# Keys of a cross-attention made in the feed-forward before it, and a Gram matrix made during a gather

## The edit

The bank's transposes and its product move into the gather block of the first layer's expert feed-forward (new `gram_tensor`, `gram_scalar`, ahead of the norm's work on their engines). All key blocks of "l2x" move into "l1f": TensorE makes them between the up and the down products, ScalarE adds the bias, and the transposed context is loaded for them into two buffers, a second time. Buffers of e2 are laid out anew so that the results survive.

```diff
@@ the gather block of experts()
             def _(pe):
                 side.rotate_tensor(pe)
+                side.gram_tensor(pe)
                 if not store_output:
                     norm_all_tensor(pe)
...
             def _(act):
+                side.gram_scalar(act)
                 if not store_output:
                     norm_all_scalar(act)
...
+        def gram_tensor(self, pe):
+            for n in range(8):
+                if n >= 4:
+                    pe.wait_ge(S("rows kept"), n - 3)
+                for m in range(4):
+                    last = nc.tensor.transpose(PS[:, 2048 + n % 4 * 512 + m * P:2048 + n % 4 * 512 + (m + 1) * P],
+                                               E["l2a_k"][:, m % 2, (2 * n + m // 2) * P:(2 * n + m // 2 + 1) * P], ident)
+                last.then_inc(S("rows turned"), 1)
+            pe.wait_ge(S("rows kept"), 8)
+            for i in range(DC):
+                product(PS[:, 2048 + 512 * i:2048 + 512 * i + D], lambda n: BANK_ROWS[:, n, i * P:(i + 1) * P],
+                        lambda n: BANK_ROWS[:, n, :], CELLS).then_inc(S("gram made"), 1)
+
+        def gram_scalar(self, act):
+            for n in range(8):
+                act.wait_ge(S("rows turned"), n + 1)
+                nc.scalar.copy(BANK_ROWS[:, 2 * n:2 * n + 2, :].rearrange("p n d -> p (n d)"),
+                               PS[:, 2048 + n % 4 * 512:2048 + n % 4 * 512 + 512]).then_inc(S("rows kept"), 1)
+            for i in range(DC):
+                act.wait_ge(S("gram made"), i + 1)
+                nc.scalar.copy(GRAM[:, i, :], PS[:, 2048 + 512 * i:2048 + 512 * i + D]).then_inc(S("gram"), 1)
@@ b2_scalar, "l1f"
+        def keep_keys(n):
+            act.wait_ge(S("l2x k"), n + 1)
+            nc.scalar.activation(KEYS2[n // 2][:, n % 2, :], bank(n % 4), ACT.Identity, bias=E["l2x_bk"][:, n % 2:n % 2 + 1])\
+                .then_inc(S("l2x ks"), 1)
+
         for g, group in enumerate(GROUPS_OF_TILES):
+            if g == 0:
+                for n in range(TILES):
+                    keep_keys(n)
             act.wait_ge(S("l1f q2 to scale"), g + 1)
...
+            if g == 0:
+                for n in range(TILES, 2 * TILES):
+                    keep_keys(n)
             for n, t in enumerate(group.tiles):
                 act.wait_ge(S("l1f q2 clipped"), t + 1)
@@ b2_tensor, between up and down products
+        pe.wait_ge(S("l1f hidden"), TILES)
+        for t in range(TILES):
+            pe.wait_ge(S(f"ctxT {t % 2}"), 16 * (t // 2 + 1))
+            for i in range(DC):
+                n = DC * t + i
+                if n >= 4:
+                    pe.wait_ge(S("l2x ks"), n - 3)
+                product(bank(n % 4), lambda k: E["l2x_wk"][:, k, i * P:(i + 1) * P], lambda k: KEYS2_CTX[t % 2][:, k, :], DC)\
+                    .then_inc(S("l2x k"), 1)
@@ the block's SyncE program
             b2_load(sp)
+            sp.wait_ge(S("l1a y"), TILES)
+            for t in range(TILES):
+                if t >= 2:
+                    sp.wait_ge(S("l2x k"), DC * (t - 1))
+                sp.dma_start(KEYS2_CTX[t % 2].rearrange("p c t -> p (c t)"), stacked("ctxT", t)).then_inc(S(f"ctxT {t % 2}"), 16)
             sp.dma_start(XN_ALL[:].rearrange("p t d -> p (t d)"), dram["l2a_v_low"]).then_inc(PARAMS_LOADED, 16)
@@ e2: out of VectorE's, ScalarE's and TensorE's programs
-            dve.wait_ge(S("gram made"), i + 1)
-            nc.vector.tensor_copy(GRAM[:, i, :], bank(4 + i)[:, 0:D]).then_inc(S("gram"), 1)
...
-            if t + 1 < TILES and r in KEYS_AT:
-                keep_keys(t + 1, KEYS_AT[r], bank(7))
...
-            if g == 0:
-                pe.wait_ge(S("rows kept"), 8)
...
-            if t + 1 < TILES and r in KEYS_AT:
-                keys(t + 1, KEYS_AT[r], 7)
```

More of the change, by code:

```diff
@@ L1247, in rotate_vector, with gram_tensor, gram_scalar @@
         def rotate_vector(self, dve, c): pass
+        def gram_tensor(self, pe): pass
+        def gram_scalar(self, act): pass
     def experts(layer, turn, capacity, softmax_first, next_params, side=None, store_output=False):
@@ L1678, in build @@
     B = views(PARAM, PARAMS_B)
+    E = views(PARAM[:, width(PARAMS_B):], PARAMS_E)
+    CELLS = 16
+    BANK_ROWS = view(REGION, 0, (CELLS, D))
+    GRAM = view(REGION, REGION.shape[1] - DC * D, (DC, D))
+    KEYS2 = [view(REGION, at + n * 1024, (DC, 512)) for at in (8192, REGION.shape[1] - DC * D - 4096) for n in range(4)]
+    KEYS2_CTX = [view(REGION, 12288, (DC, 512)), view(REGION, 20480, (DC, 512))]
     WKB = sb("l1a_wkb_rotated", [64, D])
@@ L1754, in build @@
     Q1T = [x[:, 0:P].bitcast(BF16) for x in OT]
+    assert work.at == 20480, work.at
     KA, VA = work(TOKENS, parts=64), work(TOKENS, parts=64)
@@ L1757, in build @@
     LARGEST, CLAMPED, INVERSE, TO_BITS, BACK = ([work(TILES), work(TILES)] for _ in range(5))
+    assert work.at <= REGION.shape[1] - DC * D - 4096, work.at
     SIDE16 = [x.bitcast(BF16) for x in SIDE]
@@ L2278, in build @@
     end()
-    E = views(PARAM[:, width(PARAMS_B):], PARAMS_E)
     BANK_VALUES = XN_ALL[:], E["l2a_v_high"]
-    QUADS, UNITS_E, CELLS = 2 * TILES, 8 * TILES, 16
+    QUADS, UNITS_E = 2 * TILES, 8 * TILES
     work = Work(REGION)
     QUERIES_APART = [work(32, SEQ), work(32, SEQ)]
[L2286 to L2290, removed]
-    SM2 = [work(512) for _ in range(6)]
[L2292 to L2299, removed]
+    GATED_T = [view(REGION, work.at + 512 * n, (512,)) for n in range(4)]
+    PT2 = [work(512) for _ in range(8)]
+    assert work.at == 8192
+    work.at = 12288
+    CTXT, XNE, JUNK = [work(DC, 512), work(DC, 512)], work(TILES, D), work(D)
+    SM2 = [work(512) for _ in range(6)]
     PARTS2, MIXED2, OT2 = [work(2, SEQ), work(2, SEQ)], [work(2, SEQ), work(2, SEQ)], [work(DC, P), work(DC, P)]
     LEAST2, HEAD_OF, SQUARES = [work(2) for _ in range(6)], work(2), work(TILES)
+    assert work.at <= REGION.shape[1] - DC * D - 4096, work.at
+    old_params = Work(PARAM[:, 0:width(PARAMS_B)])
+    VALUES, QT2, KEYMASK = [old_params(4, D), old_params(4, D)], old_params(DC, TOKENS), [old_params(2, KEYS), old_params(2, KEYS)]
+    RAW_B = old_params(TILES * 2 * KEYS // 4).bitcast(dram["mask_b"].dtype).rearrange("p (t k) -> p t k", k=2 * KEYS)
     def tiles_of(g):
@@ L2329, in e2_pool @@
                         K["headmask"].unsqueeze(2).broadcast_to([P, 8, SEQ]), ALU.mult).then_inc(S("l2x queries"), 1)
-    KEYS_AT, VALUES_AT, PROJECT_AT = {0: 0, 6: 1}, {2: 0, 7: 1}, 3
+    VALUES_AT, PROJECT_AT = {0: 0, 6: 1}, 3
     TURN_AT, Z_AT, SCALED_AT = {41: 0, 44: 1}, {49: 0, 52: 1}, {57: 0, 60: 1}
@@ L2412, in e2_vector @@
         norm(1, "l2x")
-        for i in range(DC):
-            dve.wait_ge(S("gram made"), i + 1)
-            nc.vector.tensor_copy(GRAM[:, i, :], bank(4 + i)[:, 0:D]).then_inc(S("gram"), 1)
         for v in range(UNITS_E + 3):
@@ L2447, in e2_scalar @@
     def e2_scalar(act):
[L2448 to L2452, removed]
         def keep_xnT(g, i, tag, ps):
@@ L2473, in keep_turned @@
             nc.scalar.copy(PT2[u % 8], bank(4 + u % 2)).then_inc(S("l2x probsT"), 1)
[L2475 to L2479, removed]
         for g in range(2):
@@ L2491, in e2_scalar @@
                 exps(w + 1)
-            if w == 0:
-                act.wait_ge(S("gram made"), DC)
             keep_turned(w)
-            if t + 1 < TILES and r in KEYS_AT:
-                keep_keys(t + 1, KEYS_AT[r], bank(7))
             if w in TURN_AT:
@@ L2514, in e2_tensor, with values @@
         banks = Banks(pe, 8)
-        def keys(t, i, at):
+        def values(t, b, to):
             pe.wait_ge(S(f"ctxT {t % 2}"), 16 * (t // 2 + 1))
[L2518 to L2523, removed]
             banks.wait(to)
@@ L2541, in bank_lengths @@
                 pe.wait_ge(S("l2a xnT"), DC * (g + 1))
-                pe.wait_ge(S("gram"), DC)
             banks.wait(at)
@@ L2553, in scores @@
             pe.wait_ge(S("l2x queries"), 4 * t + 2 * blk + 2)
-            pe.wait_ge(S("l2x ks"), DC * t + blk + 1)
             for b in range(2):
@@ L2561, in scores @@
                                             QUERIES_APART[t % 2][rows, at:at + 2, :].rearrange("p h t -> p (h t)"),
-                                            KT2[t % 2][rows, blk, b * KEYS:(b + 1) * KEYS], start=True, stop=True)
+                                            KEYS2[t][rows, blk, b * KEYS:(b + 1) * KEYS], start=True, stop=True)
             last.then_inc(S("l2x scores"), 1)
@@ L2597, in project @@
             banks.until(7, S("l2x x"), t + 1)
[L2599 to L2607, removed]
         for b in range(2):
```

## The program it belongs to

```python
x = x + _L1_ffn_ref(_layernorm(x), ...)              # feed-forward with ternary weights, "l1f"
x = x + _L2_xattn_ref(_layernorm(x), ctx, ctx, ...)  # "l2x"
x = x + _L2_attn_ref(_layernorm(x), L2_attn_k, L2_attn_v)   # a bank of 2048 rows, "l2a"

def _L2_xattn_ref(query, key, value, mask, Wq, bq, Wk, bk, ...):
    q, k, v = ...                  # k = ctx @ Wk.T + bk needs no x
    scores = q @ k.T / sqrt(DK); p = softmax(masked scores); return (p @ v) @ Wo.T + bo

def _L2_attn_ref(q, k, v):
    scores = q @ k.T               # k: the bank
    norm = linalg.norm(scores, axis=-1)      # by the kernel: sqrt(q (k.T k) q.T)
    return gelu(scores / norm * sqrt_n) @ v
```

## Baseline

| what | before |
|---|---|
| median of 3 runs | 1824.06 us (1819.66 to 1824.37) |
| the profiled execution | 1820.4 us, span 1818.6 us |
| PE busy | 1410.4 us (78%) |
| DVE busy | 794.1 us (44%) |
| ACT busy | 543.3 us (30%) |
| mean granted TensorE clock | 0.891 |

### Its profile

How to read it: one execution, slowest core, us unless ns; L and a number is a source line. 1 busy time by engine, 2 the same in 40 slices (tenths; PEclk the granted TensorE clock), 3 DMA queues, 4 the chain that set the end, 5 groups by cost and what they waited for, 6 DMA issues and landing times. The chain is left out here.

```text
span 1818.6 us, 24149 instructions
## 1 busy us (share of the span) xinstructions
PE 1410.4 (78%) x8879; PEld 1034.4 (57%) x8880; DVE 794.1 (44%) x2726; ACT 543.3 (30%) x1200; POOL 262.2 (14%) x270
## 2 busy tenths in 40 slices
PE   6999998649995389622888899976999927758992
PEld 2557776436663154411656666655999923437771
DVE  7672455764112463797346572023111134562112
ACT  2222665102210144324355552111222203211220
POOL 0000443021002205200222100003000030203003
PEclk9999999869997599865999999987999968769996
DMA  5130000045651310000100000005767612024532
GB/s 231 35 113 1 19 13 7 1 178 174 225 180 50 81 39 1 1 1 0 47 13 25 25 2 1 0 1 212 242 221 227 202 55 93 1 106 143 168 116 76
DMA packets 62452, 151.21 MB, mean 83 GB/s; under 512 B 17488, under 2 KB 41248, under 8 KB 52736
## 3 DMA queue, kind: packets, MB, share of 16 engines
q1 hardware_dynamic: 57728, 137.08, 22.7%
q0 software_dynamic: 4608, 12.59, 2.2%
HBM read 129.60 MB, written 20.04 MB: 82 GB/s over the span
## 5 line engine op out<-in xcount | busy, mean ns | idle before, releaser
L347 PE MATMUL PS<-work 128*128 128x192 f32 (+3 forms) x2248 | 474.1, 369 | 12.0 <-ACT work L1484 4.0
L347 PEld LDWEIGHTS PS<-work 128*128 128x128 f32 x2248 | 392.9, 191 | 77.1 <-issue 17.7
L1484 ACT ACTIVATE work<-PS,work 128x192 f32<-128x192 f32 (+2 forms) x272 | 124.5, 461 | 357.3 <-PE PS L347 354.6
L347 PE MATMUL PS<-XNT_all,params 128*128 128x512 f32 (+2 forms) x432 | 175.6, 553 | 7.4 <-DVE work L764 2.6
L347 PE MATMUL PS<-params,work 128*128 128x256 f32 (+1 forms) x488 | 107.0, 367 | 29.5 <-DVE X L1859 19.6
L1603 DVE COPY work<-PS 128x192 f32<-128x192 f32 (+2 forms) x68 | 27.8, 408 | 233.2 <-PE PS L347 233.2
L1636 POOL DMA_INDIRECT work<-slots_out,work x48 | 45.5, 949 | 518.3 <-SPq L1632 372.3
L347 PEld LDWEIGHTS PS<-XNT_all,params 128*128 128x128 f32 (+1 forms) x432 | 70.7, 184 | 78.5 <-issue 66.5
L347 PEld LDWEIGHTS PS<-params,work 128*128 128x128 f32 x488 | 82.6, 195 | 46.9 <-issue 32.4
L1215 POOL TENSOR_TENSOR work<-work,recs 128x512 f32<-128x512 f32 x64 | 65.4, 1042 | 261.8 <-DVE recs L798 261.8
L1387 POOL DMA_INDIRECT slots_in<-XN_all,work x48 | 47.5, 989 | 351.1 <-DVE work L1582 337.4
(11 more groups left out here) (379 smaller groups left out, 2204.5 us busy)
## 6 DMA issues: line engine op xcount, KB each, us to landing
work<-l2f_experts SPq DMA_DIRECT2D x36, 1024.0 KB, 4.9
work<-l0f_experts SPq DMA_DIRECT2D x16, 1024.0 KB, 5.0
work<-l3f_experts SPq DMA_DIRECT2D x16, 1024.0 KB, 4.9
work<-ctxT SPq DMA_DIRECT2D x16, 512.0 KB, 5.1
slots_out<-work SPq DMA_DIRECT2D x55, 128.0 KB, 2.6
work<-slots_in SPq DMA_DIRECT2D x45, 128.0 KB, 2.6
XN_all<-ctx SPq DMA_DIRECT2D x8, 512.0 KB, 3.4
params<-params_e SPq DMA_DIRECT2D x5, 726.0 KB, 5.5
```

Source lines behind the costliest of these rows:

```text
L347: last = nc.tensor.matmul(out_, lhsT(i), rhs(i), start=(first and i == 0), stop=(last_ and i == n - 1))
L1484: nc.scalar.activation(HT[n % 2][:, j, :], PS[:, k % 4 * 512:k % 4 * 512 + size], ACT.Gelu, bias=B1[n % 2][:, j:j + 1]).then_inc(S("gelu"), 1)
```

## Expected

The prediction took TensorE to bound the third layer's attention (35.93 us busy of 40.00 in the loop). Its terms, 12 + 17 - 1 - 2 = 26 us, took 1824 to 1798 us, range 1783 to 1814.

## Timing with the edit

New time over old: 0.9879, so faster.

The kernel takes 1801.49 us (median of 4 runs, 1799.88 to 1803.44), beside 1823.3 us before (median of 4): a ratio of 0.9879, 95% interval 0.9858 to 0.9900. In the profiled executions the span fell from 1818.6 to 1798.0 us, by 20.6 us; PE busy rose from 1410.4 to 1426.0 us, and the granted clock was 0.897 after 0.891.

The account below looks back on a forecast made before the run.

Parts of the forecast that it names:

- the 3 us charged for the two idle stretches: Gather and feed-forward norms, where TensorE idles: the moved work was to cost about 1 us and 2 us there.
- The start, 12 us forecast: Third layer's attention before first scores: keys and product would give 17.5 us, taken as 12 for possible half clock.
- The loop, 17 us forecast: Third layer's attention loop: removing fourteen key blocks, 1.88 us each, was to give 17 of 26 us.
- the chain through VectorE and ScalarE: Attention loop: TensorE's other 10% of time is waiting on these engines, and would show more without the keys.
- The gather, 1 us charged: Gather: transposes and product need 19.3 us at full clock; clock rises from 0.50, so about 1 us is lost.
- The feed-forward, 2 us charged: Feed-forward norms, TensorE idle 42.00 us: sixteen key blocks need some 28 us, ending near 838; 2 us charged.
- strongest way to a slower kernel: Both holes at half clock, each 12 us late, VectorE's chain binding the loop, start's gain mostly lost: 1834 us; slower 0.05.

## Looking back

### Why the prediction was nearly right, and where it was not

The change made the kernel 21.8 us faster by the medians (1823.3 to 1801.49 us) where 26 us to 1798 us were forecast. The main cause is that TensorE has less to do in the third layer's attention, which it bounded: with the bank's transposes and product alone put back, the stage's start grew by 11.6 us; with the keys put back, and the next tile's values in their old places, the start grew by 3.8 us and the loop by 10.4 us. The loop would have given some 7 us more, but for a line of the change that the forecast did not read. That the total came so near is in part luck. By the traces, the loop gave 7.4 us less than forecast and later stages lost 3.7 us, while the start gave 2.7 us more and the 3 us charged for the two idle stretches were not lost.

- **The start, 12 us forecast, 14.7 us measured.** The forecast held that the transposes save nothing and that what follows a longer idle stretch runs at half clock. Both were so. With the transposes and the product back, the next products still waited 1.57 us for the context to land. And without them the first values took 6.44 us instead of 3.62, behind 7.81 us of idle time. The loss by the clock was put too high: 5.5 of 17.5 us were taken off for it, and the values took 2.8 us longer. The Trainium skill says of TensorE that "the default state is throttled, and activity releases the throttle" (TensorE: Matmul & The Clock Gate, Part 1: The HAM clock gate); these rows agree in kind, 0.23 us an instruction before and 0.40 here.
- **The loop, 17 us forecast, 9.6 us measured: the step that failed.** The forecast took 17 of the 26 us of key products, because the chain through VectorE and ScalarE would show more. That size was about right: with one line of the change put back the loop took 158.0 us, 16.7 less than before. What was not read is that line: the change also moved the next tile's values from units 2 and 7 of a tile to units 0 and 6. With the values back in their old places, and all else as in the change, the kernel took 1791.4 us and the loop 7.1 us less. Putting back the first half alone gave 1792.54 us. So it is the place of the first half that cost the gain.
- **How that place costs time.** Two ways are in the traces, and how much each is worth is not shown. The first is a wait for a buffer: the values' buffer is free only after the mix of unit 1, and VectorE stood up to 4.3 us at the copy in unit 0, 25.6 us in six waits. The Trainium skill states that "ScalarE/VectorE/GpSimdE queues are strict FIFO" (PSUM — Partial Sum Buffer, Engine vs sequencer instructions). The trace agrees: minima, whose scores were made, started only behind a copy that waited 4.27 us, and the division behind them 1.43 us after its mix, where it starts 0.07 us after it with the values in unit 2. The second is TensorE's own order: in unit 2 the values' product (1.89 us) fills the time that the division takes, and with the values in unit 0 TensorE stood up to 3.0 us at the projection, the output product of the tile before, 12.4 us in five waits. The late division accounts for 1.4 us of such a wait of 3.0. A third buffer for the values, which would take away the first way alone, was not tried.
- **The clock's part.** In two tiles at full clock the place costs 19.8 - 18.7 = 1.1 us each. In three others the granted clock was 0.84, 0.75 and 0.92, where it is 1.00, 0.87 and 1.00 with the values in their old places, and they took 2.9, 1.6 and 1.9 us longer. The loop's other stretches gave 1.5 us back, which makes the 7.1 us.
- **The gather, 1 us charged, nothing lost.** The forecast let the clock rise from 0.50 under the moved work and charged 1 us for its slow beginning. TensorE's transposes and product ran from 577.8 to 598 us, in a stretch whose mean granted clock is 0.88; the norm's transposes started at 601.16 behind VectorE, as before at 600.87 with the block 0.2 us earlier.
- **The feed-forward, 2 us charged, nothing lost.** The sixteen key blocks, made while TensorE waits for the norms, were to end near 838 us; the last copy started at 838.41, and the second quantization's transposes at 843.27, after 843.03 before. Most of it ran at full clock (0.92 over the stretch). The two context buffers, which were to stretch the work, did not stop TensorE in the trace; its one long stop, 6.82 us, was for ScalarE's copies, which stand in order behind a scaling that waited for VectorE.
- **Not in the sum: 3.7 us lost later, 3.1 of them in one place.** The gate's products of the third layer's experts took 6.97 us after 3.85, at a granted clock of 0.50 after 0.94. They took 6.97 us also with the bank's product put back alone, and 3.85 us with the keys put back. What decides which of the two they meet is not shown; the code there is the same.

The forecast's strongest way to a slower kernel, both idle stretches at half clock, did not happen. The same passage feared that VectorE's chain would hold the loop; the place of the values, which the change itself chose, made TensorE wait for it, and the loop lost 7 us of its gain.

What stays open: with the values in their old places the loop still takes 158 us for 129.5 us of TensorE. Moving the projection two units later, in the changed order, made the loop longer (176.0 us): TensorE waited 11.4 us for the bank that projection and values share and 24.6 us in front of the turns. Another place was not tried there.

### What to carry to other kernels

When work is taken out of a tight loop, look at what is moved into its slots: a producer that moves ahead of the last reader of its buffer turns a free slot into a wait, and on an engine that does its program in order everything behind it waits as well (here minima and a division behind a copy that stood 4.27 us). Look also at what the moved work was covering in its old place. Read every line of places and orders in a change as closely as the work that it moves, and ask for each buffer who must be done with it by then. The work itself was cheap to move: the two idle stretches took about 50 us of TensorE's time (22.69 - 3.59 and 30.40 us) and no later stage waited for it.

### What the runs showed that was not expected

- Order alone cost as much here as work: with the projection two units later the loop took 176.0 us with 133.53 us of TensorE busy, as long as with the keys in it (175.5 us, 150.57 us busy).
- Fourteen key blocks made once more for nobody cost 13.3 us of the some 26 that they last, against the loop with the values in their old places; the clock was 0.97 with them and 0.96 without.
- The same 32 small products took 3.85 us in two of the eight traces and 6.97 us in six, and the two levels decided 3.1 us of a change of 21.8.
